# Attention behind the softmax, in pairs of token tiles

## The diff under test

The four transposes of two tiles go into one bank and are split by one 128x512 instruction on each of ScalarE and VectorE. The value products of both tiles follow each other, into the halves 0:256 and 256:512 of banks 0 and 1. Their results are still copied and subtracted tile by tile, but VectorE starts on either only when ScalarE has copied both. `b` counts pairs, `t` tiles.

```diff
@@ -706,14 +706,16 @@
                 act.wait_ge(shifted, ev(i, 4, b))
                 act.activation(prob[:, b, :], prob[:, b, :], ACT.Exp).then_inc(exp_done, 1)
 
-            def probs_hi(i, t):
-                act.wait_ge(pT_ps, ev(i, NT, t))
-                act.activation(pT_hi[:, t, :], ps[:, 6 + t % 2, 0:256], ACT.Copy).then_inc(pT_hi_done, 1)
+            def probs_hi(i, b):
+                act.wait_ge(pT_ps, ev(i, 4, b))
+                act.activation(pT_hi[:, 2 * b:2 * b + 2, :], ps[:, 6 + b % 2, :].rearrange("p (t c) -> p t c", t=2),
+                               ACT.Copy).then_inc(pT_hi_done, 1)
 
             def heads_hi(i, t):
-                act.wait_ge(pv_ps, ev(i, NT, t))
+                act.wait_ge(pv_ps, ev(i, 4, t // 2))
+                cols = slice((t % 2) * 256, (t % 2) * 256 + 256)
                 act.activation(o_hi[:, :, t, :, :].rearrange("p h b s -> p b h s"),
-                               ps[:, 0:2, 0:256].rearrange("p b (h s) -> p b h s", s=S),
+                               ps[:, 0:2, cols].rearrange("p b (h s) -> p b h s", s=S),
                                ACT.Copy).then_inc(o_hi_done, 1)
 
             def k_parts(p, th):
@@ -767,7 +769,6 @@
                 for k in range(8):
                     if att and proj and k == 7:
                         probs_hi(i, 0)
-                        probs_hi(i, 1)
                     if proj:
                         q_parts(p, k)
                     if not att:
@@ -786,20 +787,21 @@
                         v_hi_part(i, k, 4 + k)
                     if att and not proj and k == 2:
                         probs_hi(i, 0)
-                        probs_hi(i, 1)
                     if att and not proj and k == 3:
                         heads_hi(i, 0)
+                        heads_hi(i, 1)
+                        probs_hi(i, 1)
                 if att and proj:
                     k_parts(p, 0)
                     heads_hi(i, 0)
                     k_parts(p, 1)
-                    probs_hi(i, 2)
                     heads_hi(i, 1)
+                    probs_hi(i, 1)
                 if att and proj:
                     k_scale(p, 0, 4)
                 for t in range(NT if att or split else 0):
-                    if att and t + 2 < NT and not (proj and t == 0):
-                        probs_hi(i, t + 2)
+                    if att and t % 2 and t + 3 < NT:
+                        probs_hi(i, t // 2 + 2)
                     if att and proj and not split and t < HG:
 
                         out_weights_hi(G - 1, t, wq_hi)
@@ -811,8 +813,9 @@
                         expert_weights_hi(0, 0, t)
                     if not proj and KC <= t < KC + IC:
                         down_weights_hi(0, 0, t - KC)
-                    if att and t + 1 < NT and not (proj and t == 0):
+                    if att and t % 2 and t + 1 < NT:
                         heads_hi(i, t + 1)
+                        heads_hi(i, t + 2)
                     if att and proj and t == 5:
                         q_rms(p, 4)
                     if split and 1 <= t < 1 + KC:
@@ -1108,15 +1111,16 @@
                 dve.tensor_tensor(t, t, rowinv[:, b, :].unsqueeze(2).to_broadcast([P, 8, S]),
                                   ALU.mult).then_inc(prob_done, 1)
 
-            def probs_lo(i, t):
-                dve.wait_ge(pT_hi_done, ev(i, NT, t))
-                dve.tensor_tensor(pT_lo[:, t, :], ps[:, 6 + t % 2, 0:256], pT_hi[:, t, :],
-                                  ALU.subtract).then_inc(pT_split, 1)
+            def probs_lo(i, b):
+                dve.wait_ge(pT_hi_done, ev(i, 4, b))
+                dve.tensor_tensor(pT_lo[:, 2 * b:2 * b + 2, :], ps[:, 6 + b % 2, :].rearrange("p (t c) -> p t c", t=2),
+                                  pT_hi[:, 2 * b:2 * b + 2, :], ALU.subtract).then_inc(pT_split, 1)
 
             def heads_lo(i, t):
-                dve.wait_ge(o_hi_done, ev(i, NT, t))
+                dve.wait_ge(o_hi_done, ev(i, NT, t | 1))
+                cols = slice((t % 2) * 256, (t % 2) * 256 + 256)
                 dve.tensor_tensor(o_lo[:, :, t, :, :].rearrange("p h b s -> p b h s"),
-                                  ps[:, 0:2, 0:256].rearrange("p b (h s) -> p b h s", s=S),
+                                  ps[:, 0:2, cols].rearrange("p b (h s) -> p b h s", s=S),
                                   o_hi[:, :, t, :, :].rearrange("p h b s -> p b h s"),
                                   ALU.subtract).then_inc(o_split, 1)
 
@@ -1177,7 +1181,6 @@
                         row_max(i, 2 * k + 1)
                     if att and k == 7:
                         probs_lo(i, 0)
-                        probs_lo(i, 1)
                     q_lo_part(p, k)
                     if not att:
 
@@ -1203,25 +1206,29 @@
                     normalise(i, 0)
                     row_max(i, 2)
                     probs_lo(i, 0)
-                    probs_lo(i, 1)
                     normalise(i, 1)
                     heads_lo(i, 0)
+                    heads_lo(i, 1)
                     add_output(i - 1, NT - 2)
                     row_max(i, 3)
                     v_lo_part(i, 1, 5)
                     add_output(i - 1, NT - 1)
+                    probs_lo(i, 1)
                     normalise(i, 2)
                 elif att:
                     heads_lo(i, 0)
+                    heads_lo(i, 1)
+                    probs_lo(i, 1)
                 for t in range(NT if att or split else 0):
                     if att and 1 <= t <= (NT if split or not proj else NT - LATE):
                         add_output(i, t - 1)
                         if not proj:
                             third_stats(t - 1)
-                    if att and t + 2 < NT:
-                        probs_lo(i, t + 2)
-                    if att and t + 1 < NT:
+                    if att and t % 2 and t + 3 < NT:
+                        probs_lo(i, t // 2 + 2)
+                    if att and t % 2 and t + 1 < NT:
                         heads_lo(i, t + 1)
+                        heads_lo(i, t + 2)
                     if not proj and t == 1:
                         normalise(i, 3)
                     if att and proj and t in (1, 2):
@@ -1601,29 +1608,28 @@
                 pe.matmul(ps[:, bank, :], ones[:, :], ksq_hi[:, th, :], start=True, stop=False)
                 pe.matmul(ps[:, bank, :], ones[:, :], ksq_lo[:, th, :], start=False, stop=True).then_inc(ssq_k_ps, 1)
 
-            def transpose_probs(i, t):
-                b = t // 2
-                if t % 2 == 0:
-                    pe.wait_ge(prob_done, ev(i, 4, b))
-                if t >= 2:
-                    pe.wait_ge(pT_split, ev(i, NT, t - 2))
-                for m in range(2):
-                    col = ((t % 2) * 2 + m) * P
-                    last = pe.transpose(ps[:, 6 + t % 2, m * P:(m + 1) * P], prob[:, b, col:col + P], ident[:, :])
+            def transpose_probs(i, b):
+                pe.wait_ge(prob_done, ev(i, 4, b))
+                if b >= 2:
+                    pe.wait_ge(pT_split, ev(i, 4, b - 2))
+                for m in range(4):
+                    last = pe.transpose(ps[:, 6 + b % 2, m * P:(m + 1) * P], prob[:, b, m * P:(m + 1) * P], ident[:, :])
                 last.then_inc(pT_ps, 1)
 
-            def heads_out(i, t):
-
-                pe.wait_ge(pT_split, ev(i, NT, t))
-                if t == 0:
+            def heads_out(i, b):
+
+                pe.wait_ge(pT_split, ev(i, 4, b))
+                if b == 0:
                     pe.wait_ge(scaled, 4 * i + 4)
                 else:
-                    pe.wait_ge(o_split, ev(i, NT, t - 1))
-                for n, (v, pt) in enumerate(((v_hi, pT_hi), (v_hi, pT_lo), (v_lo, pT_hi))):
-                    for r in range(2):
-                        rows = slice(r * S, (r + 1) * S)
-                        last = pe.matmul(ps[:, r, 0:256], v[rows, t, :], pt[rows, t, :],
-                                         start=(n == 0), stop=(n == 2))
+                    pe.wait_ge(o_split, ev(i, NT, 2 * b - 1))
+                for t in (2 * b, 2 * b + 1):
+                    cols = slice((t % 2) * 256, (t % 2) * 256 + 256)
+                    for n, (v, pt) in enumerate(((v_hi, pT_hi), (v_hi, pT_lo), (v_lo, pT_hi))):
+                        for r in range(2):
+                            rows = slice(r * S, (r + 1) * S)
+                            last = pe.matmul(ps[:, r, cols], v[rows, t, :], pt[rows, t, :],
+                                             start=(n == 0), stop=(n == 2))
                 last.then_inc(pv_ps, 1)
 
             def output(i, t, hi, lo):
@@ -1668,7 +1674,6 @@
                             if first:
                                 pe.wait_ge(v_split, 2)
                             transpose_probs(i, 0)
-                            transpose_probs(i, 1)
                         project_q(p, u)
                         if not att and u == 0:
                             pe.wait_ge(ln_k, 1)
```

(12 more changed lines are left out.)

## The computation

```python
scores = jnp.einsum('bhqd,bhkd->bhqk', q, k) * scale
scores = scores + attention_mask[:, :, :, :kv_len]
probs = jax.nn.softmax(scores.astype(jnp.float32), axis=-1).astype(q.dtype)
out = jnp.einsum('bhqk,bhkd->bhqd', probs, v)
out = out.transpose(0, 2, 1, 3).reshape(bsz, q_len, H * HD)
return out @ Wo.T
```

## Baseline

| | |
|---|---|
| time, median of three (lowest, highest) | 972.21 us (970.10, 973.71) |
| span of the profiled execution | 971.6 us |
| mean granted TensorE clock | 0.976 of full speed |
| TensorE (PE) busy | 875.8 us, 90% |
| VectorE (DVE) busy | 657.3 us, 68% |
| ScalarE (ACT) busy | 558.7 us, 58% |
| GpSimd (POOL) busy | 451.5 us, 46% |
| busy in the window 300 to 355 us, inside the loop | PE 55.00, DVE 36.56, ACT 29.33 us |
| busy in the window 520 to 575 us, where the last iteration runs | PE 51.30, DVE 48.53, ACT 22.70 us |

### Profiler output for the unedited kernel

How to read it: one execution, slowest core, us unless ns; L and a number is a source line. 1 busy time by engine, 2 the same in 40 slices (tenths; PEclk the granted TensorE clock), 3 DMA queues, 4 the chain that set the end, 5 groups by cost and what they waited for, 6 DMA issues and landing times. The chain is left out here.

```text
span 971.6 us, 20361 instructions
## 1 busy us (share of the span) xinstructions
PE 875.8 (90%) x7531; PEld 537.3 (55%) x7531; DVE 657.3 (68%) x1195; ACT 558.7 (58%) x1109; POOL 451.5 (46%) x440
## 2 busy tenths in 40 slices
PE   6789999999999999999999998898888888779882
PEld 2756446465464554645646454665656666556650
DVE  6985865757667667586577989766676656667650
ACT  4777853836628447376383433476666656666651
POOL 6733704406126052071341202456776766777754
PEclk9899999999999999999999999999999999999996
DMA  7050020200201102002011013698989988998965
GB/s 285 3 152 2 1 109 1 109 1 0 108 0 48 60 0 108 0 0 108 1 44 66 1 37 117 216 349 235 241 240 243 241 233 238 254 248 231 234 148 65
DMA packets 34124, 116.10 MB, mean 119 GB/s; under 512 B 5408, under 2 KB 7456, under 8 KB 27808
## 3 DMA queue, kind: packets, MB, share of 16 engines
q1 hardware_dynamic: 19600, 82.39, 23.6%
q0 software_dynamic: 13888, 33.02, 18.0%
q10 hardware_dynamic: 592, 0.08, 0.1%
HBM read 92.33 MB, written 21.04 MB: 117 GB/s over the span
## 5 line engine op out<-in xcount | busy, mean ns | idle before, releaser
L482 POOL TENSOR_TENSOR reg_x<-reg_x,mask_sb 128x512 f32<-128x512 f32 x32 | 40.2, 1286 | 230.1 <-DVE reg_x L1091 230.1
L1437 PE MATMUL ps<-wo_hi,reg_b 128*128 128x512 f16 x448 | 142.8, 380 | 0.0
L565 POOL DMA_INDIRECT out_x<-reg_h,to_now x62 | 103.7, 1673 | 36.4 <-POOL to_now L559 24.0
L496 POOL TENSOR_TENSOR reg_c<-sq,reg_c 128x512 f16<-128x512 f32 x64 | 76.4, 1194 | 62.3 <-ACT reg_c L701 62.3
L1437 PE MATMUL ps<-hT_hi,wq_hi 128*128 128x512 f16 x256 | 97.0, 379 | 0.0
L1437 PE MATMUL ps<-hT_lo,wq_hi 128*128 128x512 f16 x256 | 97.0, 379 | 0.0
L1437 PE MATMUL ps<-hT_hi,wq_lo 128*128 128x512 f16 x256 | 97.0, 379 | 0.0
L1437 PE MATMUL ps<-reg_x,reg_b 128*128 128x512 f16 x192 | 53.3, 436 | 37.4 <-issue 31.8
L1437 PE MATMUL ps<-wo_lo,reg_b 128*128 128x512 f16 x224 | 84.9, 379 | 0.0
L1437 PEld LDWEIGHTS ps<-wo_hi,reg_b 128*128 128x128 f16 x448 | 43.7, 98 | 55.4 <-issue 9.1
L695 ACT ACTIVATE reg_a<-ps 128x512 f16<-128x512 f32 x64 | 38.0, 594 | 61.0 <-PE ps L1437 60.9
(11 more groups left out here) (268 smaller groups left out, 2476.3 us busy)
## 6 DMA issues: line engine op xcount, KB each, us to landing
reg_c<-in_wgu SPq DMA_DIRECT2D x16, 1024.0 KB, 7.6
reg_x<-in_wgu SPq DMA_DIRECT2D x16, 1024.0 KB, 8.1
wq_st<-in_wq SPq DMA_DIRECT2D x8, 1024.0 KB, 6.5
wo_st<-in_wo SPq DMA_DIRECT2D x8, 1024.0 KB, 4.8
reg_c<-in_wd SPq DMA_DIRECT2D x16, 512.0 KB, 5.4
reg_x<-in_wd SPq DMA_DIRECT2D x16, 512.0 KB, 5.6
wkv_st<-in_wkv SPq DMA_DIRECT2D x8, 512.0 KB, 7.1
reg_x<-in_x_half SPq DMA_DIRECT2D x8, 256.0 KB, 5.6
```

Of the source, the lines that this page charges most:

```text
L482: pool.tensor_tensor(t, t, mask_sb[:, :].unsqueeze(1).to_broadcast([P, 8, S]), ALU.add).then_inc(masked, 1)
L496: pool.tensor_tensor(sq_lo[:, j // 2, 8 * th:8 * th + 8, j % 2, :], sq32[:, u % 2, :].rearrange("p (b s) -> p b s", s=S), w, ALU.subtract) ...
L565: pool.indirect_dma_start(out, bass.IndirectOffsetOnAxis(ap=to_now[0:SW, par, h:h + 1], axis=0), y[par][0:SW, h, :], None, compute_op=ALU. ...
L1437: last = pe.matmul(dst, lhsT(c), rhs(c), start=(m == 0), stop=(m == n - 1))
```

## On the chip

New time over old: 1.0121, so slower.

The kernel after takes 986.47 us, the median of ten runs (983.63 to 996.78). The kernel before took 976.62 us beside it, the median of ten (970.10 to 984.87). The two medians lie 9.9 us apart. The ratio of the two kernels is 1.0121, with a 95% interval of 1.0092 to 1.0149: slower by about 12 us, and the 9.9 us lie within the interval too. The profiled executions have spans of 971.6 us before and 985.5 us after.

The account below looks back on a forecast made before the run. The prediction took TensorE to bound the attention loop, with ScalarE and VectorE finishing in its shadow. From 972.2 us it subtracted 6.1 saved around value products and added 16 of first-output waits: 982 us, range 977 to 987.

Parts of the forecast that it names:

- the last iteration: Eighth iteration, where VectorE is nearly full: no wait of the first output product counted, 2 us allowed either way.
- TensorE bounds the loop, so its time counts in full: Attention loop: TensorE busy all 55.0 us from 300 to 355 us; removed time and new waits count in full.
- The wait of the first output product: Seven iterations: TensorE waits about 2.3 us for tile 0's subtraction, held up by tile 1's copy; 16 us.
- 0.11 us longer net: Second key half in the loop: its product takes 0.11 us more, moving its end to about 313.74.
- The saving around the value product: Gaps around each value product, about 0.19 us, paid once per pair of tiles: 32 times, 6.1 us saved.
- The later outputs should just hold: Later output products in the loop: a whole output product (2.6 us) lies between value product and use, so no wait.
- ScalarE gets the copy in ahead of TensorE's need, and only the saving stays, 966 us: Strongest opposing case, in the loop: tile 1's copy comes early enough to cover the wait, 966 us; faster given 6%.

## Afterwards

### Why the mechanism of the prediction held, and where its sizes failed

The main cause of the slowdown is one wait in each of seven iterations: TensorE stands still for 2.34 us ahead of the first output product, 16.4 us in all. VectorE's subtraction of tile 0 waits there for ScalarE's copy of tile 1, which stands in ScalarE's order behind the copy, square and split of the second key half. Moving that one copy ahead of the key half turned the change from 1.2% slower (ratio 1.0121) into 0.75% faster (0.9925, interval 0.9892 to 0.9958), with all seven waits gone.

What failed is sizes in the sum, 972.2 for the kernel before, less 6.1 saved, plus 16 of waits. The first term was furthest off: 972.2 us stood for a kernel that takes 976.62. Within the change, the last iteration failed: the sum counted it as a saving of 0.8 us, and it cost 1.4. The single steps:

- "TensorE bounds the loop, so its time counts in full": held. VectorE and ScalarE lost 13.6 and 5.3 us of work and it brought nothing. TensorE's waits of 16.4 us appeared in full: up to the end of the last iteration, the kernel with that copy moved ahead is 16.5 us shorter.
- The wait of the first output product, forecast at about 2.3 us in seven iterations, 16 us: held, with 2.34 us and 16.4 us. ScalarE reached its next operation 1.65 us behind the start of the key half's first activation, in both kernels, and after the change that operation is tile 1's copy. One number on the way was wrong: the key product was said to end "0.11 us longer net". Two value products in a row ahead of it cost 0.76 us where one had cost 0.44, so 0.32 more. The times of the forecast had been moved by about as much (the copy by 0.31), so the result did not suffer.
- The saving around the value product, forecast at 0.19 us for a pair: mis-sized. A round of the loop became 0.99 us shorter once the wait was gone (63.47 to 62.48 us), 0.25 for each of its four pairs and 7.0 us in seven rounds, where the forecast had 5.3. The prediction took the gaps around the value product alone; behind the sums of query squares, a pair with its transposes cost 1.33 us where two single tiles had cost 1.58.
- "The later outputs should just hold": held. In the seven rounds of the kernel after, TensorE has no wait but the one of 2.18 us (by the profile's modelled ends) in each.
- The last iteration, to which the sum gave 0.8 us of saving and 2 us either way: failed in its sign, and 2.2 us off. With that copy moved ahead and only the last iteration taken back to single tiles, the stretch from the first value product to the last transpose of the normalised tokens was 452.9 us, against 454.3 with pairs. TensorE's waits in the last iteration were 5.5 us with pairs and 3.7 us with single tiles. That they come from VectorE, which is busy for 48.53 of 55 us there and gets its subtractions in lumps of two, is argued from the names in those waits and was not isolated further.
- The total: forecast +9.8 us on a base of 972.2 us, so 982 us. The medians lie 9.9 us apart, the ratio makes it about 12 us, and up to the end of the last iteration the traces show +10.9. That the forecast difference came so close is in part luck, since the saving in the loop, 1.7 us too small, made up for most of the 2.2 us of the last iteration. The base, the median of three runs at 972.21 us, was low, and ten runs of the same kernel have 976.62 us. With that base the sum would be 986 us. The measured median of 986.47 us lies at the upper edge of the range of 977 to 987 us, and four of the ten runs lie above it; a range about three runs that already spread over 3.6 us was too narrow at the top.
- The chances, with 87% for slower and 7% for the same: the interval of the ratio lies wholly above 1, and wholly below 1.02. Where a change under 2% counts as the same, the outcome is the one that was given 7%, and the sum's own 1.0% already pointed to it.
- "ScalarE gets the copy in ahead of TensorE's need, and only the saving stays, 966 us": that is what the kernel does with that copy moved ahead. It was 6.5 us faster than the kernel before beside it, about the size named, but it takes another order of ScalarE's work than the change has.

### What to carry to other kernels

When two tiles are merged into one step, list for each engine what stands between the first tile's input and the second's. A join such as "subtract only when both are copied" moves the first result behind everything that sits between the two copies, here the three activations of another product. Place the second copy beside the first where the engine is idle anyway (1.23 us free here), and price each stage by itself: the same pairing that saved 7.0 us in the TensorE-bound loop cost 1.4 us in the last iteration, where VectorE is nearly full. That VectorE's load is the reason there is likely, but not shown.

### What was not expected of the hardware

A wait of TensorE can cost more than its length, and not in proportion. Seven waits of 2.18 us each left the granted clock at 1.00 throughout the loop. With ScalarE's copy of tile 1 placed later still, behind two more of its steps, the seven waits were 3.91 us long, and behind every one of them the clock fell to 1.2 GHz and cost another 1.7 us: the stretch from the first value product to the last transpose grew by 24 us where the waits alone had grown by 12. In the loop this was measured at these two lengths only; where between them it sets in is open.

Nor does the clock fall behind long waits alone. In the kernel after it fell to 1.2 GHz at 592.2 us as well (0.57 in the 4 us from 592 us), though no wait in the 15 us ahead was longer than 0.94 us. What TensorE had done there, for the 2.4 us ahead, was a row of 96 matmuls of 16 columns each. With tile 1's copy moved ahead of the key half, the same matmuls ran at another time, and the clock stayed at 1.00.
